# Attention kernel: sums applied to the result at the end, copies of the turned probabilities shared by two engines, projections every third unit

## The chip, the cores and the metric

The kernel runs on one core of a Trainium2 chip. The metric is the device time of one execution in microseconds (us), from the median of three runs. TensorE (PE in the profile) multiplies matrices, VectorE (DVE), ScalarE (ACT) and GpSimd (POOL) work element by element, and SyncE (SP) only starts transfers here.

## What is computed

One transformer block in float32: a layer norm, causal attention with 16 heads of 64, a second norm, and a layer of 8 experts of which each token uses 2. The change lies in the attention. Cut to that part, for 4 batches of 1024 tokens:

```python
k, v = split((x @ w_kv_down) @ w_kv_up); q = x @ w_q
att = einsum('bqhd,bkhd->bhqk', q, k) * 64**-0.5
att = where(causal, att, -inf)
att = softmax(att, axis=-1)          # exp(att - row max) / row sum
y = einsum('bhqk,bkhd->bqhd', att, v)
y @ w_out
```

## The kernel before

`block_kernel` runs stages one after the other, with a barrier between them: `setup` (small tables and the modulation rows), `before` (first norm, latent and values), `attend`, `after` (output projection, second norm, choice of experts), `plan`, `experts`, `combine`.

`attend` goes over 32 pairs of heads (4 batches times 8 pairs), n = 0 to 31. A pair has 16 units: unit u is head u % 2 of the pair and query block i = u // 2 of 128 queries, with i + 1 key blocks under the causal mask, so units grow from 128 to 1024 keys wide. A unit goes through this chain:

- PE `score` (L631): the scores into `a_ps`, two matmuls for each chunk of keys (`a_ka`, `a_kb`), since a float32 is kept as a high and a low part.
- DVE `maximum` (L748): scale, mask and row maximum, `a_s` and `a_nmax`.
- ACT `exponent` (L699): exp and row sums, `a_p` and `a_rsum`.
- DVE `normalise` (L756, L758): reciprocal of the sums, and `a_p` times it.
- PE `turn` (L642): transposes of `a_p` in rounds of up to 4 blocks into `a_pt` (two buffers).
- ACT `take` (L711): a copy of each round to `a_pT`.
- PE `values` (L654), after both heads of a query block: the product with the values into `a_py`; DVE `result` (L765) copies it to `a_yT`, and SP `store` (L586) writes the pair out.

Each engine has its own fixed order, written out by hand, in loops over u; they meet at semaphores only. PE runs `score` of unit u, `turn` of unit u - LAG, on odd u `values` of a block some units back, and at the units of `PROJECT_AT` a quarter of the next pair's projection (`project`, L618 for q and L621 for k, into the single bank `a_pp`). Each quarter is split by ACT (`part_high`, L692) and DVE (`part_low`, L740). After the second quarter SP's `lay_out` (L568) makes 4 moves of `a_q`, after the fourth 8 moves of `a_ka` and `a_kb`, 256 KB each, from one place of the on-chip memory to another. The next pair's unit 0 waits on PE for all twelve (`qk_ready`):

```python
if u == 0:
    pe.wait_ge(qk_ready[k], QK * (half(n, k) + 1))
```

PE works in order, so what stands behind that wait, the turns and values of the pair before too, waits with it.

Of the kernel before, what the change touches and what calls it, by code (L numbers as in the profile page):

```python
# [26 lines left out]
ds = bass.ds  # L27
# [84 lines left out]
def block_kernel(nc, x, wkd, wku, wq, wo, wg, gamma, beta, w1, b1, w2, b2, c, wmod, out):  # L112
    top = ExitStack()
    with top:
# [17 lines left out]
        y_d = dram("attended", [NP, P, T])  # L132
        x1_d = dram("x_after_attention", [N, C])
# [20 lines left out]
        mod_bc = sb("mod_bc", [P, B, 4, C])  # L154
# [15 lines left out]
        with ExitStack() as mem:  # L170
            hT = sb("hT", [P, KC, N], ctx=mem)
            latT = sb("latT", [P, N], ctx=mem)
            before(nc, sb, ps, sem, xf, wkd, wku, v_d, hT, latT, ident, mhalf, mod_cols)
            attend(nc, sb, ps, sem, wq, wku, v_d, y_d, hT, latT, ident, causal)
        with ExitStack() as mem:
            w_all = sb("w_all", [P, E, FC * C], ctx=mem)
            w_in = sem("w_in")
            after(nc, sb, ps, sem, xf, y_d, wo, wg, w1, w2, w_all, w_in, x1_d, h2_d, rows_d,
                  ident, mhalf, before_me, ones_bf, iota_e, base_e, mod_bc, counts, best, chosen,
                  place)  # L180
            plan(nc, sb, ps, sem, rows_d, ones_bf, counts, zeros, base_e, part, iota_t, steps,
                 tri8, best, chosen, place, gate, plan_e, plan_r, gather_at)
            experts(nc, sb, ps, sem, w1, w_all, w_in, rows_d, eo_d, b2, ident, bias1, norm_g, norm_b,
                    plan_e, plan_r)
        combine(nc, sb, sem, eo_d, x1_d, h2_d, outf, mod_bc, gate, gather_at)


def setup(nc, sb, ps, sem, v):


    with ExitStack() as mem:
# [25 lines left out]
        s_bc = sem("s_bc")  # L217

        with nc.Block() as block:
            @block.sync  # L220
            def _(sp):
                at = 0
                for src, q in ((v["gamma"], P), (v["beta"], P), (v["b1"], P), (v["c"], P)):
                    n = src.shape[0] * src.shape[1] // q
                    sp.dma_start(flat[at:at + n, :], src.rearrange("r (k p) -> (r k) p", p=q)).then_inc(s_small, DMA)
                    at += n
                sp.dma_start(wm[:, :, :], v["wmod"].rearrange("(k p) n -> p k n", p=P)).then_inc(s_load, DMA)

                sp.wait_ge(s_rowsdone, 1)
                sp.dma_start(v["mod_d"][:, :], rows[:, :]).then_inc(s_rowsout, DMA)  # L230
                sp.wait_ge(s_rowsout, DMA)
                for b in range(B):
                    sp.dma_start(v["mod_bc"][:, b, :, :].rearrange("p a c -> p (a c)"),
                                 v["mod_d"][b, 2 * C:6 * C].partition_broadcast(P)).then_inc(s_bc, DMA)
                sp.wait_ge(s_bc, B * DMA)
# [247 lines left out]
assert GROUPS == E  # L483
LAG = 3
PROJECT_AT = (2, 4, 6, 8)


def attend(nc, sb, ps, sem, wq, wku, v_d, y_d, hT, latT, ident, causal):
# [3 lines left out]
    with ExitStack() as mem:  # L492
# [11 lines left out]
        yT = sb("a_yT", [P, 2, T], ctx=mem)  # L504
        nmax = sb("a_nmax", [P, 2, UNITS], ctx=mem)
        rsum = sb("a_rsum", [P, 2, UNITS], ctx=mem)
        rinv = sb("a_rinv", [P, 2, UNITS], ctx=mem)
        spot = sb("a_spot", [P, 1], ctx=mem)
# [14 lines left out]
        inv_done = sem("a_inv_done")  # L523
        norm_done = sem("a_norm_done")
        t_done = sem("a_t_done")
        pT_ready = sem("a_pT_ready")
        pv_done = sem("a_pv_done")
        y_copied = sem("a_y_copied")
        QK = 12 * DMA

# [15 lines left out]
        def column(n):  # L546

            return (n // PAIRS) * T

        with nc.Block() as block:  # L550
            @block.sync
            def _(sp):
# [31 lines left out]
                def store(n, k):  # L584
                    sp.wait_ge(y_copied, QT * (n + 1))
                    sp.dma_start(y_d[ds(n, 1), :, :].rearrange("a p t -> (a p) t"), yT[:, k, :]).then_inc(y_out[k], DMA)  # L586

                def body(n, k):
                    last = isinstance(n, int) and n == NP - 1
                    if not last:  # L590
# [3 lines left out]
                    if not (isinstance(n, int) and n == 0):  # L594
                        store(n - 1, 1 - k)
                    if not last:
                        lay_out(n + 1, 1 - k)

# [5 lines left out]
                store(NP - 1, 1)  # L604
                for k in range(2):
                    sp.wait_ge(y_out[k], DMA * NP // 2)

            @block.tensor
            def _(pe):
                def project(n, k, r):  # L610

                    if r == 0:
                        pe.wait_ge(w_ready[k], 2 * DMA * (half(n, k) + 1))
                    need(pe, low_done, 4 * n + r)
# [7 lines left out]
                    mm.then_inc(projected, 1)  # L622

# [11 lines left out]
                def turn(n, u):  # L635

                    pe.wait_ge(norm_done, UNITS * n + u + 1)
                    for r in range(ROUNDS[u]):
                        at = FIRST_ROUND[u] + r
                        need(pe, pT_ready, NR * n + at - 1)  # L640
# [5 lines left out]
                def values(n, k, i):  # L646
# [3 lines left out]
                    pe.wait_ge(pT_ready, NR * n + FIRST_ROUND[2 * i + 2])  # L650
# [8 lines left out]
                def body(n, k):  # L659
                    first = isinstance(n, int) and n == 0  # L660
                    last = isinstance(n, int) and n == NP - 1
                    for u in range(UNITS):
# [3 lines left out]
                        elif not first:  # L666
                            turn(n - 1, UNITS + u - LAG)
                        if u % 2 == 1:
                            if u >= 5:
                                values(n, k, (u - 5) // 2)  # L670
                            elif not first:
                                values(n - 1, 1 - k, QT + (u - 5) // 2)
                        if u in PROJECT_AT and not last:
                            project(n + 1, 1 - k, PROJECT_AT.index(u))

# [3 lines left out]
                turn(NP - 1, UNITS - 3)  # L679
                turn(NP - 1, UNITS - 2)  # L680
                values(NP - 1, 1, QT - 2)
                turn(NP - 1, UNITS - 1)
                values(NP - 1, 1, QT - 1)

            @block.scalar
            def _(act):
# [15 lines left out]
                def take(n, u):  # L702

                    i, h = u // 2, u % 2
                    for r in range(ROUNDS[u]):
                        at = FIRST_ROUND[u] + r
                        act.wait_ge(t_done, NR * n + at + 1)
                        if r == 0:
                            need(act, pv_done, QT * n + i - 1)
                        blocks = min(4, BLOCKS[u] - 4 * r)  # L710
                        act.copy(probT[:, i % 2, h, 4 * r:4 * r + blocks, :].rearrange("p j c -> p (j c)"),  # L711
                                 p_t[at % 2][:, 0:blocks * P]).then_inc(pT_ready, 1)

                def body(n, k):
                    first = isinstance(n, int) and n == 0
                    last = isinstance(n, int) and n == NP - 1
                    for u in range(UNITS):
                        if u >= LAG:
                            take(n, u - LAG)
                        elif not first:  # L720
                            take(n - 1, UNITS + u - LAG)
                        exponent(n, k, u)
                        if u in PROJECT_AT and not last:
# [7 lines left out]
                take(NP - 1, UNITS - 3)  # L731
# [4 lines left out]
            def _(dve):  # L736
# [6 lines left out]
                def maximum(n, k, u):  # L743
# [3 lines left out]
                    held(dve, s_done, UNITS * n + u + 1, spot[:, :])  # L747
# [5 lines left out]
                def normalise(n, k, u):  # L753
                    w = BLOCKS[u] * P
                    dve.wait_ge(exp_done, UNITS * n + u + 1)
                    dve.reciprocal(rinv[:, k, u:u + 1], rsum[:, k, u:u + 1]).then_inc(inv_done, 1)  # L756
                    dve.wait_ge(inv_done, UNITS * n + u + 1)
                    dve.tensor_scalar(prob[:, u % 4, 0:w], prob[:, u % 4, 0:w], rinv[:, k, u:u + 1], None,  # L758
                                      ALU.mult).then_inc(norm_done, 1)
# [6 lines left out]

                def body(n, k):
                    first = isinstance(n, int) and n == 0
                    last = isinstance(n, int) and n == NP - 1
                    for u in range(UNITS):  # L770

                        if u >= 2:
                            normalise(n, k, u - 2)
                        elif not first:
                            normalise(n - 1, 1 - k, UNITS + u - 2)
                        maximum(n, k, u)
                        if u % 2 == 0:
                            if u >= 6:
                                result(n, k, u // 2 - 3)
                            elif not first:  # L780
                                result(n - 1, 1 - k, QT + u // 2 - 3)
                        if u in PROJECT_AT and not last:
                            if u == PROJECT_AT[0]:
                                dve.wait_ge(qk_ready[k], QK * (half(n, k) + 1))
                            part_low(n + 1, PROJECT_AT.index(u))
# [4 lines left out]
                normalise(NP - 1, 1, UNITS - 2)  # L790
                normalise(NP - 1, 1, UNITS - 1)
                result(NP - 1, 1, QT - 3)
                result(NP - 1, 1, QT - 2)
                result(NP - 1, 1, QT - 1)


def after(nc, sb, ps, sem, xf, y_d, wo, wg, w1, w2, w_all, w_in, x1_d, h2_d, rows_d, ident, mhalf,
          before_me, ones_bf, iota_e, base_e, mod_bc, counts, best, chosen, place):


    with ExitStack() as mem:
# [30 lines left out]
        c_w = sem("c_w")  # L832
        y_in = [sem(f"c_y_in{i}") for i in range(2)]
# [19 lines left out]
        with nc.Block() as block:  # L853
            @block.sync
            def _(sp):
                sp.dma_start(w_o[:, :, :], wo.rearrange("(a p) n -> p a n", p=P)).then_inc(c_w, DMA)
                sp.dma_start(w_g[:, :, :], wg.rearrange("(k p) n -> p k n", p=P)).then_inc(c_w, DMA)

# [110 lines left out]
            def _(dve):  # L969
                def body(g):  # L970
# [73 lines left out]
                    assert links.k == LINKS, links.k  # L1044
                rounds(dve, body, GROUPS)
# [408 lines left out]
```

## Time and profile before

| what | value |
|---|---|
| median of 3 runs | 2258.99 us (2254.34 to 2259.05) |
| the profiled execution | 2259.16 us, span 2257.5 us |
| PE busy | 1885.3 us, 84% |
| DVE busy | 1214.8 us, 54% |
| ACT busy | 937.2 us, 42% |
| POOL busy | 209.4 us, 9% |
| mean granted clock of PE | 0.926 of full speed |

The span runs from the first to the last instruction. PE busy counts modelled ends of pipelined matmuls, so a busy PE is not a PE at its peak. The attention lies between 165 and 1334 us of the span.

### The profile page before, as it was taken

To read this page: it belongs to the slowest core of one execution; us is meant where nothing else is said; L and a number is where in the kernel's file an instruction comes from. 1 tells how busy PE (TensorE), PEld (TensorE's weight loads), DVE (VectorE), ACT (ScalarE), POOL (GpSimd) and SP (SyncE) were. 2 spreads that over 40 slices of the span, in tenths; PEclk is the share of its full clock that TensorE was granted. 3 is DMA by queue.
4 is the path that set the end of the run, shared out by engine and by line. 5 is a ranking of instruction groups with operands and counts; after the bars stand their busy time and mean duration, and the time that the engine had idled before them with its cause. 6 is when DMAs were issued, how large, how long until landed. Compare 5 with 4: busy or idle time off the path is not lost. (4 is left out here: it accounts for less than half of the span.)

```text
span 2257.5 us, 46308 instructions
## 1 busy us (share of the span) xinstructions
PE 1885.3 (84%) x13452; PEld 1498.3 (66%) x13453; DVE 1214.8 (54%) x4170; ACT 937.2 (42%) x2280; POOL 209.4 (9%) x268
## 2 busy tenths in 40 slices
PE   3776999999999999999999977775299999999900
PEld 1334776777767677776777766664299999999800
DVE  2434676676767767677676735554233333333236
ACT  0324676776767777676776740000011111111100
POOL 0000000000000000000000002333200000000065
PEclk7988999999999999999999988887599999999955
DMA  3445445464544545445464426664355555555355
GB/s 97 186 178 131 120 116 131 104 154 113 121 121 112 146 111 132 118 115 135 104 149 117 114 85 205 205 204 139 122 185 184 180 175 181 186 184 178 129 194 180
DMA packets 183453, 329.73 MB, mean 146 GB/s; under 512 B 16044, under 2 KB 124820, under 8 KB 183288
## 3 DMA queue, kind: packets, MB, share of 16 engines
q1 hardware_dynamic: 169256, 297.93, 45.5%
q0 software_dynamic: 9936, 27.15, 3.4%
q10 hardware_dynamic: 4224, 4.19, 0.6%
q8 instruction: 19, 0.31, 0.1%
q14 instruction: 18, 0.15, 0.0%
HBM read 163.64 MB, written 64.91 MB: 101 GB/s over the span
## 5 line engine op out<-in xcount | busy, mean ns | idle before, releaser
L699 ACT ACTIVATE a_p<-a_s,a_nmax 128x640 f32<-128x640 f32 (+7 forms) x512 | 399.0, 779 | 224.4 <-DVE a_nmax L748 175.4
L748 DVE CUSTOM_DVE_ANT_0 a_s<-a_ps,causal 128x640 f32<-128x640 f32 (+7 forms) x512 | 385.5, 753 | 103.9 <-issue 80.0
L642 PE MATMUL a_pt<-ident,a_p 128*128 128x128 f32 x2304 | 348.8, 276 | 49.4 <-DVE a_p L758 43.3
L711 ACT COPY a_pT<-a_pt 128x512 f32<-128x512 f32 (+3 forms) x768 | 339.1, 476 | 79.8 <-PE a_pt L642 75.2
L631 PE MATMUL a_ps<-a_ka,a_q 128*128 128x512 f32 (+2 forms) x768 | 355.3, 463 | 15.9 <-DMA a_kb<-a_low 13.0
L642 PEld LDWEIGHTS a_pt<-ident,a_p 128*128 128x128 f32 x2304 | 264.9, 140 | 107.9 <-DVE a_p L758 70.0
L654 PE MATMUL a_py<-a_pT,a_v 128*64 128x128 f32 x4608 | 308.1, 278 | 1.5 <-ACT a_pT L711 0.7
L758 DVE TENSOR_SCALAR a_p<-a_p,a_rinv 128x640 f32<-128x640 f32 (+7 forms) x512 | 266.4, 520 | 18.2
L654 PEld LDWEIGHTS a_py<-a_pT,a_v 128*64 128x64 f32 x4608 | 246.4, 136 | 44.8 <-issue 34.5
L1237 PEld LDWEIGHTS e_ph<-e_xT,e_w 128*128 128x128 f32 x2272 | 266.1, 193 | 7.3 <-issue 2.6
L1237 PE MATMUL e_ph<-e_xT,e_w 128*128 128x128 f32 x2272 | 266.7, 276 | 3.2 <-DMA e_w<-in_L_ffn_W_dram 2.2
L1276 ACT ACTIVATE e_hT<-e_ph,channels 128x128 f32<-128x128 f32 x284 | 81.0, 368 | 449.5 <-PE e_ph L1237 449.5
L631 PE MATMUL a_ps<-a_kb,a_q 128*128 128x512 f32 (+2 forms) x768 | 261.7, 348 | 0.0
L1248 PE MATMUL e_po<-w_all,e_hT 128*128 x1136 | 257.1, 380 | 0.8 <-DVE e_yo L1296 0.8
L1248 PEld LDWEIGHTS e_po<-w_all,e_hT 128*128 128x128 f32 x1136 | 210.6, 190 | 26.6 <-issue 1.2
L631 PEld LDWEIGHTS a_ps<-a_ka,a_q 128*128 128x128 f32 x768 | 144.7, 188 | 109.4 <-issue 47.9
L740 DVE TENSOR_TENSOR a_low<-a_pp,a_high 128x512 fp32r<-128x512 f32 x128 | 88.5, 691 | 224.0 <-ACT a_high L692 224.0
L1289 DVE TENSOR_SCALAR e_xT<-e_px,channels 128x128 f32<-128x128 f32 x142 | 51.8, 406 | 242.7 <-PE e_px L1226 242.7
L631 PEld LDWEIGHTS a_ps<-a_kb,a_q 128*128 128x128 f32 x768 | 145.9, 190 | 41.1 <-issue 29.7
L919 PE MATMUL c_po<-c_wo,c_y 128*128 128x256 f32 x512 | 141.5, 443 | 34.2 <-DVE c_x L1005 21.7
L919 PEld LDWEIGHTS c_po<-c_wo,c_y 128*128 128x128 f32 x512 | 113.8, 226 | 56.7 <-DVE c_x L1005 21.2
L894 POOL TENSOR_TENSOR c_rstd<-c_ve,mhalf 128x4 f32<-128x4 f32 x16 | 16.4, 1022 | 1271.9 <-DVE c_ve L995 1271.7
(158 smaller groups left out, 1523.7 us busy)
## 6 DMA issues: line engine op xcount, KB each, us to landing
e_w<-in_L_ffn_W_dram SPq DMA_DIRECT2D x71, 1024.0 KB, 5.0
values<-b_v SPq DMA_DIRECT2D x32, 512.0 KB, 2.6
a_v<-values SPq DMA_DIRECT2D x32, 512.0 KB, 4.4
a_q<-a_high SPq DMA_DIRECT2D x64, 256.0 KB, 4.4
a_q<-a_low SPq DMA_DIRECT2D x64, 256.0 KB, 4.9
a_ka<-a_high SPq DMA_DIRECT2D x64, 256.0 KB, 3.7
a_ka<-a_low SPq DMA_DIRECT2D x64, 256.0 KB, 4.5
a_kb<-a_high SPq DMA_DIRECT2D x64, 256.0 KB, 4.8
```

The costliest lines, as they stand in the source:

```text
L631: mm = pe.matmul(p_s[h][:, at:at + w], q_s[k][:, h, i * P:(i + 1) * P], keys[:, h, at:at + w], start=(part == 0), stop=(part == 1))
L642: mm = pe.transpose(p_t[at % 2][:, (j % 4) * P:(j % 4 + 1) * P], prob[:, u % 4, j * P:(j + 1) * P], ident[:, :])
L654: mm = pe.matmul(p_y[h * D:(h + 1) * D, 0:P], vals[:, k, j, h * D:(h + 1) * D], probT[:, i % 2, h, j, :], start=(j == 0), stop=(j == i), s ...
L699: act.activation(prob[:, u % 4, 0:w], scor[:, u % 2, 0:w], ACT.Exp, scale=-1.0, bias=nmax[:, k, u:u + 1], accum_out=rsum[:, k, u:u + 1]).t ...
L711: act.copy(probT[:, i % 2, h, 4 * r:4 * r + blocks, :].rearrange("p j c -> p (j c)"), p_t[at % 2][:, 0:blocks * P]).then_inc(pT_ready, 1)
L740: dve.tensor_tensor(low[:, r // 2, col], p_p[:, :], high[:, r // 2, col].bitcast(F32), ALU.subtract).then_inc(low_done, 1)
L748: dve.tensor_tensor_reduce(out=scor[:, h, 0:w], in0=p_s[h][:, 0:w], in1=causal[:, T - w:T], scale=-SCALE, scalar=3e38, op0=ALU.add, op1=AL ...
L758: dve.tensor_scalar(prob[:, u % 4, 0:w], prob[:, u % 4, 0:w], rinv[:, k, u:u + 1], None, ALU.mult).then_inc(norm_done, 1)
L919: mm = pe.matmul(p_o[:, j * C:(j + 1) * C], y_t[:, j // 2, a, (j % 2) * P:(j % 2 + 1) * P], w_o[:, a, :], start=(a == 0), stop=(a == PAIRS ...
L1237: mm = pe.matmul(p_h[k][:, f * P:(f + 1) * P], w1_t[:, k, c, f * P:(f + 1) * P], xT[:, c, :], start=(c == 0), stop=(c == KC - 1))
L1248: mm = pe.matmul(p_o[:, 0:C], hT[:, k, f, :], w_all[:, ds(e, 1), f * C:(f + 1) * C].rearrange("p a n -> p (a n)"), start=(f == 0), stop=(f ...
L1276: act.activation(hT[:, k, f, :], p_h[k][:, f * P:(f + 1) * P], ACT.Relu, bias=bias1[:, ds(e, 1), f], scale=1.0).then_inc(hT_lo, 1)
```

## The change

- `normalise` goes. Turns read the unscaled exponentials. The reciprocals of all 16 sums of a pair are taken at once by DVE (`invert`, at u = 3 of the next pair), turned by PE (`turn_scales`, at u = 13), copied by DVE (`keep_scales`, u = 14), written out by SP and read back spread over the partitions (`spread_scales`, one write and two reads), and POOL multiplies the pair's result by them and stores it, in place of SP.
- `take` of the odd units from 5 on goes to DVE, 10 of a pair's 24 rounds.
- `LAG` goes from 3 to 2; `values` keep their place.
- `PROJECT_AT` goes from units 2, 4, 6, 8 to 1, 4, 7, 10. `part_low` runs at the end of the DVE's next unit, behind its `maximum` and `take`, instead of at the end of the same unit.
- DVE's `result` stands ahead of `maximum`.
- The four broadcast loads of `mod_bc` go from the end of `setup` to the start of `after`, behind two weight loads and ahead of the loads of the attention's result.

```diff
-LAG = 3
-PROJECT_AT = (2, 4, 6, 8)
+BY_DVE = [u % 2 == 1 and u >= 4 for u, r in ROUND_OF]
+LAG = 2
+VALUES_LAG = 2
+PROJECT_AT = (1, 4, 7, 10)
+SCALES_AT = 13
...
+                def spread_scales(n):
+                    sp.wait_ge(invT_copied, n + 1)
+                    sp.dma_start(r_d[ds(n, 1), :, :].rearrange("a u q -> (a u) q"), rinvT[:, :]).then_inc(scales_out, DMA)
+                    sp.wait_ge(scales_out, DMA * (n + 1))
+                    need(sp, scaled, n)
+                    for h in range(2):
+                        rows = r_d[ds(n, 1), :, :].rearrange("a (i h) q -> a h i q", h=2)[:, h, :, :]
+                        sp.dma_start(scales[h * D:(h + 1) * D, :].rearrange("p (i q) -> p i q", q=P),
+                                     rows.broadcast_to([D, QT, P])).then_inc(scales_in, DMA)
...
+            @block.gpsimd
+            def _(pool):
+                def body(n, k):
+                    pool.wait_ge(y_copied, QT * (n + 1))
+                    pool.wait_ge(scales_in, 2 * DMA * (n + 1))
+                    pool.tensor_tensor(yT[:, k, :], yT[:, k, :], scales[:, :], ALU.mult).then_inc(scaled, 1)
+                    pool.wait_ge(scaled, n + 1)
+                    pool.dma_start(y_d[ds(n, 1), :, :].rearrange("a p t -> (a p) t"), yT[:, k, :]).then_inc(y_out[k], DMA)
...
-                    pe.wait_ge(norm_done, UNITS * n + u + 1)
+                    pe.wait_ge(exp_done, UNITS * n + u + 1)
...
                 def body(n, k):
                     for u in range(UNITS):
-                        if u >= 2:
-                            normalise(n, k, u - 2)
-                        elif not first:
-                            normalise(n - 1, 1 - k, UNITS + u - 2)
+                        if u % 2 == 0:
+                            i = (u - 2 - LAG - VALUES_LAG) // 2
+                            if i >= 0:
+                                result(n, k, i)
+                            elif not is_first(n):
+                                result(n - 1, 1 - k, QT + i)
                         maximum(n, k, u)
...
+                        if u >= LAG:
+                            take(n, u - LAG)
+                        elif not is_first(n):
+                            take(n - 1, UNITS + u - LAG)
+                        if u - 1 in PROJECT_AT and not is_last(n):
+                            if u - 1 == PROJECT_AT[0]:
+                                dve.wait_ge(qk_ready[k], QK * (half(n, k) + 1))
+                            part_low(n + 1, PROJECT_AT.index(u - 1))
```

On DVE, in the second pair, before: the fourth low part (`a_low`) stands behind unit 8's maximum (the first ISA row of 128x640).

```order
L748 ISA a_s,a_nmax<-a_ps,causal 128x640
L748 ISA a_nmax 128x1
L765 COPY a_yT<-a_py 128x128
L740 TENSOR_TENSOR a_low<-a_pp,a_high 128x512
L756 RECIPROCAL a_rinv<-a_rsum 128x1
L758 TENSOR_SCALAR a_p<-a_p,a_rinv 128x512
L748 ISA a_s,a_nmax<-a_ps,causal 128x640
```

The same place of the changed kernel, from unit 10's maximum (the first row) on; the second row of 128x768 is unit 11's.

```order
L795 ISA a_s,a_nmax<-a_ps,causal 128x768
L795 ISA a_nmax 128x1
L795 ISA a_s,a_nmax<-a_ps,causal 128x768
L795 ISA a_nmax 128x1
L810 COPY a_pT<-a_pt 128x512
L810 COPY a_pT<-a_pt 128x128
L786 TENSOR_TENSOR a_low<-a_pp,a_high 128x512
```

The fourth low part now comes three units later, behind unit 11's maximum and two copies of unit 9.

On PE, before, the fourth projection (`a_pp`) stands in unit 8, with the scores of unit 8 above it and those of unit 9 under it.

```order
L631 MATMUL a_ps<-a_ka,a_q 128x512
L631 MATMUL a_ps<-a_kb,a_q 128x512
L631 MATMUL a_ps<-a_ka,a_q 128x256
L631 MATMUL a_ps<-a_kb,a_q 128x256
L642 MATMUL a_pt<-ident,a_p 128x128 x3
L621 MATMUL a_pp<-latT,a_wk 128x512
L631 MATMUL a_ps<-a_ka,a_q 128x512
```

In the changed kernel it stands in unit 10, behind the turn of unit 8 (5 blocks), and unit 11 follows with its scores, the turn of unit 9 and the values of block 3.

```order
L686 MATMUL a_pt<-ident,a_p 128x128 x5
L654 MATMUL a_pp<-latT,a_wk 128x512
L671 MATMUL a_ps<-a_ka,a_q 128x512
L671 MATMUL a_ps<-a_kb,a_q 128x512
L671 MATMUL a_ps<-a_ka,a_q 128x256
L671 MATMUL a_ps<-a_kb,a_q 128x256
L686 MATMUL a_pt<-ident,a_p 128x128 x5
L700 MATMUL a_py<-a_pT,a_v 64x128 x8
```

So the last projection, and with it the eight moves of keys, moved two units back on PE, while the first use of what they bring, the next pair's unit 0, stayed.

## Rows read from the trace of the kernel before

**Rows 1.** The head of the page.

```profile
span 2257.5 us, 46308 instructions
...
```

**Rows 2.** 100 us of attention: busy PE, PEld, DVE, ACT, POOL; clock; DMA share, GB/s.

```profile
...
700.00:800.00 100.00, 95.19 (x776) 71.78 (x774) 72.59 (x260) 72.53 (x171) 0.00 (x0) 1.00 0.52 132
...
```

**Rows 3.** PE's waits, 210 to 1350 us: total us, times, longest.

```profile
...
PE a_pt L642 <- DVE a_p L758: 41.2, 91, 0.6
...
```

**Rows 4.** Timeline, units 6 to 8: start, us, work [idle before, releaser].

```profile
...
702.77 0.44 PE L642 MATMUL a_pt<-ident,a_p 128*128 128x128 f32 x2 [0.26 <-DVE a_p L758]
...
705.70 0.69 DVE L740 TENSOR_TENSOR a_low<-a_pp,a_high 128x512 fp32r<-128x512 f32 x1 [1.15 <-ACT a_high L692]
...
706.97 0.55 PE L642 MATMUL a_pt<-ident,a_p 128*128 128x128 f32 x3 [0.64 <-DVE a_p L758]
...
707.35 1.02 PE L621 MATMUL a_pp<-latT,a_wk 128*128 x2
...
```

**Rows 5.** Groups by line, attention: count, busy us, mean ns.

```profile
...
L758 DVE TENSOR_SCALAR a_p<-a_p,a_rinv 128x512 f32<-128x512 f32 (+1 forms) x505 | 263.8, 522 | 18.0
...
```

**Rows 6.** Groups by line and form, 40 to 200 us: a DVE copy from PSUM.

```profile
...
L423 DVE COPY b_v<-b_pv 128x512 f32<-128x512 f32 x32 | 22.1, 690 | 23.2 <-PE b_pv L455 14.4 <-DMA values<-b_v 8.4
...
```

**Rows 7.** Timeline of SP's transfers, from one pair to the second after it.

```profile
...
698.92 0.40 SPq L562 DMA_DIRECT2D a_v<-values  x1
...
711.06 0.46 SPq L568 DMA_DIRECT2D a_ka<-a_high  x1
...
717.27 1.14 SPq L568 DMA_DIRECT2D a_kb<-a_low  x1
...
770.10 0.40 SPq L562 DMA_DIRECT2D a_v<-values  x1
...
```

**Rows 8.** Timeline of the first pair: last low part, first score.

```profile
...
181.02 0.69 DVE L740 TENSOR_TENSOR a_low<-a_pp,a_high 128x512 fp32r<-128x512 f32 x1 [2.78 <-ACT a_high L692]
...
193.40 0.58 PE L631 MATMUL a_ps<-a_ka,a_q 128*128 128x256 f32 x1 [13.04 <-DMA a_kb<-a_low]
...
```

**Rows 9.** Timeline of PE: units 10 and 12, then 0 of the next pair.

```profile
...
710.25 0.50 PE L631 MATMUL a_ps<-a_ka,a_q 128*128 128x512 f32 x1
...
711.68 0.66 PE L642 MATMUL a_pt<-ident,a_p 128*128 128x128 f32 x4 [0.46 <-DVE a_p L758]
...
715.21 0.50 PE L631 MATMUL a_ps<-a_ka,a_q 128*128 128x512 f32 x1
...
724.41 0.39 PE L631 MATMUL a_ps<-a_ka,a_q 128*128 128x256 f32 x1
...
```

**Rows 10.** Timeline of DVE: unit 10's maximum.

```profile
...
712.96 0.95 DVE L748 CUSTOM_DVE_ANT_0 a_s<-a_ps,causal 128x768 f32<-128x768 f32 x1
...
```

**Rows 11.** Timeline of PE in the later stage: 32 matmuls behind a pause.

```profile
...
1387.29 7.17 PE L919 MATMUL c_po<-c_wo,c_y 128*128 128x256 f32 x32 [3.14 <-DVE c_x L1005]
```

**Rows 12.** The same stage, another pause of equal length.

```profile
...
1448.09 10.05 PE L919 MATMUL c_po<-c_wo,c_y 128*128 128x256 f32 x32 [3.14 <-DVE c_x L1005]
```

**Rows 13.** Busy and granted clock behind those two pauses; columns as in rows 2.

```profile
...
1387.29:1394.10 6.81, 6.81 (x32) 6.00 (x32) 1.94 (x10) 0.00 (x0) 5.57 (x6) 1.00 1.02 328
...
1448.09:1453.90 5.81, 5.81 (x14) 4.59 (x15) 1.94 (x10) 0.00 (x0) 4.59 (x5) 0.50 1.04 351
...
```

**Rows 14.** Timeline of SP and PE at the end of setup.

```profile
...
25.58 0.26 SPq L230 DMA_DIRECT2D mod_rows<-rows  x1
27.64 1.77 SPq L233 DMA_DIRECT2D mod_bc<-mod_rows  x4
36.63 0.38 SPq L361 DMA_DIRECT2D b_wkd<-in_L_attn_w_kv_down_dram  x1
...
```

**Rows 15.** Timeline at the end of the attention.

```profile
...
1328.81 1.97 PE L654 MATMUL a_py<-a_pT,a_v 128*64 128x128 f32 x32 [0.73 <-ACT a_pT L711]
...
1331.14 0.34 SPq L586 DMA_DIRECT2D attended<-a_yT  x1
1334.24 0.40 SPq L856 DMA_DIRECT2D c_wo<-in_L_attn_w_out_dram  x1
...
```

More of the change, by code:

```diff
@@ L593, in body @@
                         load_weights(n + 2, k)
-                    if not (isinstance(n, int) and n == 0):
-                        store(n - 1, 1 - k)
-                    if not last:
+                    if not is_last(n):
                         lay_out(n + 1, 1 - k)
+                    if not is_first(n):
+                        spread_scales(n - 1)
                 load_weights(0, 0)
@@ L622, in project, with turn_scales @@
                     mm.then_inc(projected, 1)
+                def turn_scales(n):
+                    if not (isinstance(n, int) and n >= NP - 2):
+                        pe.wait_ge(low_done, 4 * (n + 3))
+                    pe.wait_ge(inv_done, n + 1)
+                    pe.transpose(p_p[0:UNITS, 0:P], rinv[:, :], ident[:, :]).then_inc(invT_done, 1)
                 def score(n, k, u):
@@ L665, in body @@
                             turn(n, u - LAG)
-                        elif not first:
+                        elif not is_first(n):
                             turn(n - 1, UNITS + u - LAG)
                         if u % 2 == 1:
[L669 to L673, printed above, removed]
+                            i = (u - 1 - LAG - VALUES_LAG) // 2
+                            if i >= 0:
+                                values(n, k, i)
+                            elif not is_first(n):
+                                values(n - 1, 1 - k, QT + i)
+                        if u in PROJECT_AT and not is_last(n):
                             project(n + 1, 1 - k, PROJECT_AT.index(u))
+                        if u == SCALES_AT and not is_first(n):
+                            turn_scales(n - 1)
                 for r in range(4):
@@ L719, in body @@
                             take(n, u - LAG)
-                        elif not first:
+                        elif not is_first(n):
                             take(n - 1, UNITS + u - LAG)
                         exponent(n, k, u)
-                        if u in PROJECT_AT and not last:
+                        if u in PROJECT_AT and not is_last(n):
                             if u == PROJECT_AT[0]:
@@ L751, in maximum, with take @@
                                              accum_out=nmax[:, k, u:u + 1]).then_inc(max_done, 1)
[L753 to L759, printed above, removed]
+                def take(n, u):
+                    i, h = u // 2, u % 2
+                    for r in range(ROUNDS[u]):
+                        at = FIRST_ROUND[u] + r
+                        if not BY_DVE[at]:
+                            continue
+                        dve.wait_ge(t_done, NR * n + at + 1)
+                        need(dve, pv_done, QT * n + i - 1)
+                        blocks = min(4, BLOCKS[u] - 4 * r)
+                        dve.tensor_copy(probT[:, i % 2, h, 4 * r:4 * r + blocks, :].rearrange("p j c -> p (j c)"),
+                                        p_t[at % 2][:, 0:blocks * P]).then_inc(pT_dve, 1)
                 def result(n, k, i):
@@ L787, in _ @@
+                        if u == 3 and not is_first(n):
+                            invert(n - 1, 1 - k)
+                        if u == SCALES_AT + 1 and not is_first(n):
+                            keep_scales(n - 1)
                 for r in range(4):
@@ L857, in _ @@
                 sp.dma_start(w_g[:, :, :], wg.rearrange("(k p) n -> p k n", p=P)).then_inc(c_w, DMA)
+                for b in range(B):
+                    sp.dma_start(mod_bc[:, b, :, :].rearrange("p a c -> p (a c)"),
+                                 mod_d[b, 2 * C:6 * C].partition_broadcast(P)).then_inc(bc_in, DMA)
                 def load(g):
```

133 lines of the change are left out of this document (75 added, 58 removed).

## The prediction, made before the changed kernel was timed

> **What bounds the kernel now.** I read the page for the whole span [rows 1], then the busy time of a stretch of the attention [rows 2]. The reader is to see PE busy 95% at full granted clock, while DVE and ACT are at 73% each. So PE sets the pace, and only what makes PE wait counts. The list of PE's waits [rows 3] then names one large one: turns that wait for the normalised probabilities, 41.2 us in 91 waits. The timeline shows why [rows 4]: in the units with a projection DVE stands idle until ACT has made the high part (1.15 us ahead of the low part at 705.70), so `normalise` behind it is late, and PE idles 0.26 us in unit 6 and 0.64 us in unit 8.
>
> The other thing to look at does not wait today. A pair takes (770.10 - 698.92) / 2 = 35.59 us [rows 7]. Its last low part is done just ahead of the first move of keys at 711.06, the eighth move is issued 6.2 us later [rows 7], and the next pair's unit 0 starts at 724.41 [rows 9]. How long these moves need is seen where nothing hides them, in the first pair: from the end of the fourth low part (181.02 + 0.69) to the first score at 193.40 are 11.69 us, and PE's wait there ends with the last `a_kb` [rows 8]. So the steady pairs have 724.41 - 711.06 = 13.35 us for something that takes 11.7. The spare is 1.7 us a pair.
>
> **The normalisation.** DVE loses 263.8 us of multiplications [rows 5] and as many reciprocals, and turns no longer wait for them. What PE can win per pair are the waits of units 6, 8 and 10, 0.26, 0.64 and 0.46 us [rows 4, 9], and some 0.2 us of pipeline refill at each, about 1.2 us up to unit 9 and 0.7 behind it. With LAG 2 a turn of unit u - 2 follows the score of unit u. Unit u - 2's maximum (0.95 us at 768 keys [rows 10]) and exponential (the same within 0.2 us, an estimate) run during two PE units of 1.5 to 3 us, so I cost the shorter lag at nothing; the cover is the score, turn and values of unit u - 1. If it failed, some of the 41.2 us would stay.
>
> **Copies on DVE.** A 512 wide copy from PSUM takes DVE 0.69 us [rows 6]. Ten a pair, some narrower, are about 6 us, less than what `normalise` frees (263.8 / 32 = 8.2 us). DVE stays under PE in sum, but two of them (unit 9's, 0.69 and about 0.25) now stand ahead of the last low part.
>
> **Projections.** PE's work is the same, but the last quarter goes from unit 8 to unit 10, and its low part from there to the end of DVE's unit 11. Count from PE's start of unit 10:
> - Unit 10: score 0.8 (it ends at 711.68 - 0.46 - 710.25 = 0.97 [rows 9], the next work overlaps its tail), turn of 5 blocks 0.5, projection 0.85 (1.02 less its tail [rows 4]). Unit 11 starts at 2.15.
> - Its score ends at 3.1, its maximum 0.95 later, then the copies 0.69 and 0.25, then the low part 0.69 [rows 4, 6, 10]. These sum to 5.7; consecutive DVE instructions overlap a little, I take 5.5.
> - The eight moves and their landing: 11.69 [rows 8]. The keys are there at 17.2.
> - PE, if nothing held it: unit 11 about 2.35 (score 0.8, turn 0.5, values 1.0), units 12 to 15 as now, 724.41 - 715.21 = 9.20 [rows 9], and 0.4 for two more blocks and the turn of the scales. Unit 0 could start at 14.1.
>
> So PE comes 3.1 us too early, and since it works in order, the turns and values of units 14 and 15 wait too. The wait that was hidden becomes the longest of the pair.
>
> The other part of the period, unit 0 to unit 10, takes 35.59 - 14.16 = 21.4 us now. It loses one projection quarter (0.85), three blocks of turns by the lag (0.3) and the waits (1.2): 19.1 us. The new period is 19.1 + 17.2 = 36.3 us, 0.7 longer. There are 31 such periods: +22 us. The uncertain terms (waits won, DVE's overlaps, small new waits in units 5 to 9, where PE's units get as short as 0.9 us) move the period by -0.4 to +0.5 us: +9 to +37 us.
>
> **The clock.** A pause of 3.1 us in PE, 31 times, is new. The later stage has such pauses of 2.9 to 3.1 us, seven of them, and behind three of them the granted clock was 0.50, PE's lower level of 1.2 GHz, and behind four 1.00 [rows 13]; of the two rows there, four pauses were like the first and three like the second. The same 32 matmuls took 7.17 us behind the one and 10.05 us behind the other [rows 11, 12]: 2.88 us. Nothing in the attention of before shows this, as PE never pauses for long there. Bounds are 0 and 31 x 2.88 = +89 us; the rate of the rows gives 31 x 3/7 x 2.88 = +38 us, which I take, since the pause has the same length.
>
> The Trainium skill speaks against this change: "TensorE: Matmul & The Clock Gate", section "HAM oscillation — how this bites in real kernels", tells of a kernel whose every tile starts with a cold clock because a transfer wait recurs in each. By that rule the term would be the upper bound, and the sum some 2373 us; the rows of this case bear it out for three pauses of seven.
>
> **Scales.** One turn a pair is in the sum. The write and two reads stand in SP's queue behind the eight moves and ahead of the next values' load, which waits for unit 3 anyway; that wait is their cover, and the 13 us from there to the values' first use. POOL is idle in the attention [rows 2], so its multiplication is hidden, with two pairs of time until the buffer is written again. At the end nothing hides them: today the stage ends 3.1 us after the store's issue at 1331.14 [rows 15]. New in that chain are a write of the scales (as `mod_rows`, 2.1 us to the next issue [rows 14]), their reads (about 3, an estimate from 3.1) and the multiplication (1 to 2 us, an estimate: nothing like it is in the trace), less 2.0 us that run beside the last values [rows 15]. Together +4.5 us (bounds +1 and +8).
>
> **Broadcast loads.** `setup` waits for them from 27.64 to 36.63 [rows 14]; without them it ends about 8.7 us earlier. In `after` they stand ahead of the attention's result in the queue, and PE waits there for just that. The delay is between their issue, 1.8 us, and all of 8.7 us; since the queue is then full of large loads I take 7. Net -1.7 us (bounds -7 and 0).
>
> **Sum.** Against the profiled execution, 2259.16 us, which is the median of the three runs (2258.99) within 0.2 us: 22 + 38 + 4.5 - 1.7 = +63, so **2322 us**.
>
> **The rivals.**
> - The forecast: unit 0 waits for the keys, and some of the pauses take the clock down. 2290 to 2350 us. Chance 0.46.
> - The pauses never take the clock down (four of seven did not, and the work ahead of them is denser here): 2259 + 22 + 3 = 2284, within 2262 to 2290. Chance 0.17.
> - Every pause takes it down, 2373 us, 2350 to 2390. Chance 0.13.
> - Not slower: the keys are there in time. This decides once the low part is done 0.7 us earlier or the moves take 0.7 us less than I count; with no wait left at all PE alone sets the period, 19.1 + 14.1 = 33.2 us, and the kernel gains 31 x 2.4 - 3 = 71 us: 2188. For it speaks that a gain of PE's old waits (41.2 us and refills) is certain, and that my 5.5 us are a sum of six terms. Against it: 3.1 us are missing, and the 6.2 us between first and last issue are the same in the steady pairs as in the first. A mixed case, with a wait too short to bother the clock, lies at 2200 to 2254. Chance 0.20.
> - DVE or ACT hold PE up in units 5 to 9, where the units are short. It needs 0.7 us a pair to be seen, and PE's pause at unit 0 stays whole, as the moves then start later too: 31 x 0.7 = 22 us on top of the forecast, 2344. Its chance is within those above; 0.04 goes to a result within 0.2% by such parts cancelling.
>
> Faster by over 0.2%: 0.20. Within 0.2%, 4.5 us, about what a measurement of this kernel can tell from no change: 0.04. Slower: 0.76. The range leaves out the lower half of the faster case and the end of the upper one: 2225 to 2375 us. The forecast's own range is 2290 to 2350.
>
> **What the profile after would show.** PE's waits: hardly any for `a_pt`, and one for `a_kb` on `a_low`, about 31 times and near 3 us each. The period of `a_v` issues: 37 to 38 us. From the fourth low part to the next unit 0: 11.7 us. The granted clock in the attention: below 1.00, with drops behind unit 0's start. DVE 10 to 15% less busy there. `setup` 9 us shorter, `after`'s first matmul some 7 us later behind its stage's start. The prediction is wrong if the wait on `a_kb` is absent or under a microsecond, which could come from a low part that is done sooner, and its clock term alone is wrong if the clock stays at 1.00 in spite of such waits.

## The result: 2.6% slower, by the wait that was forecast

The changed kernel takes 2316.85 us (median of 4 runs, 2311.59 to 2319.93) against 2258.83 us for the kernel before: a ratio of 1.0259, 95% interval 1.0234 to 1.0284. The forecast was 2322 us. The profiled execution took 2314.54 us, 55.4 more than the 2259.16 of before.

The page after: its head, the busy time of each engine, and the granted clock in 40 slices.

```profile
span 2312.6 us, 46424 instructions
...
PE 1890.2 (82%) x13484; PEld 1541.2 (67%) x13485; DVE 1102.3 (48%) x3530; ACT 804.1 (35%) x1960; POOL 303.7 (13%) x332
...
PEclk8988999999999999999999987888599999999955
...
```

PE has the same work as before (1885.3 us then) in a longer span [rows 1], and the 40 slices don't show where it waits. VectorE lost 112 us of work and ScalarE 133, and the kernel is slower all the same. The list of PE's waits in the attention says why (engine, line, what it waited for: total us, times, longest).

```profile
...
PE a_ps L671 <- DMA a_kb<-a_low: 96.2, 31, 3.7
PE c_po L990 <- DMA c_y<-attended: 30.4, 1, 30.4
...
```

The 41.2 us of waits for normalised probabilities [rows 3] are gone. In their place stand 31 waits for the keys, 3.1 us each. The transfers of one pair on SP, as in [rows 7]:

```profile
...
710.60 0.39 SPq L578 DMA_DIRECT2D a_v<-values  x1
...
725.57 0.46 SPq L584 DMA_DIRECT2D a_ka<-a_high  x1
...
731.84 1.14 SPq L584 DMA_DIRECT2D a_kb<-a_low  x1
...
747.98 0.38 SPq L578 DMA_DIRECT2D a_v<-values  x1
...
```

From the first move of keys to the eighth are 6.3 us, as before. The timeline of PE, from a unit 0 to unit 10 of the same pair, as in [rows 9]:

```profile
...
737.23 0.38 PE L671 MATMUL a_ps<-a_ka,a_q 128*128 128x256 f32 x1 [3.08 <-DMA a_kb<-a_low]
...
757.55 0.50 PE L671 MATMUL a_ps<-a_ka,a_q 128*128 128x512 f32 x1
...
```

The timeline of DVE behind it: unit 11's maximum, two copies, the last low part [rows 10]:

```profile
...
760.68 0.95 DVE L795 CUSTOM_DVE_ANT_0 a_s<-a_ps,causal 128x768 f32<-128x768 f32 x1 [1.14 <-issue]
...
761.55 0.88 DVE L810 COPY a_pT<-a_pt 128x512 f32<-128x512 f32 x2
762.35 0.68 DVE L786 TENSOR_TENSOR a_low<-a_pp,a_high 128x512 fp32r<-128x512 f32 x1
...
```

And the timeline of PE at the next two unit 0s:

```profile
...
774.66 0.38 PE L671 MATMUL a_ps<-a_ka,a_q 128*128 128x256 f32 x1 [3.01 <-DMA a_kb<-a_low]
...
810.69 0.58 PE L671 MATMUL a_ps<-a_ka,a_q 128*128 128x256 f32 x1 [3.05 <-DMA a_kb<-a_low]
...
```

The low part ends at 763.03, 5.5 us behind the start of unit 10 at 757.55. Unit 0 follows at 774.66, 11.6 us later. Before, it ended 0.8 us behind the start of unit 10 at 710.25 [rows 9], as its row in the timeline of DVE shows:

```profile
...
710.34 0.69 DVE L740 TENSOR_TENSOR a_low<-a_pp,a_high 128x512 fp32r<-128x512 f32 x1 [1.25 <-ACT a_high L692]
...
```

The next thing to see is that the pair from 737.23 to 774.66 takes 37.4 us and the one from 774.66 to 810.69 only 36.0. The stretches of 3.3 us that begin 1.7 us behind the two unit 0s (start:end, length, busy PE, PEld, DVE, ACT, POOL, granted clock, DMA share, GB/s):

```profile
...
738.90:742.20 3.30, 3.29 (x22) 2.96 (x24) 1.67 (x5) 1.22 (x5) 0.00 (x0) 0.52 0.68 159
776.30:779.60 3.30, 3.26 (x37) 2.64 (x38) 1.88 (x6) 1.25 (x5) 0.00 (x0) 1.00 0.62 155
...
```

The first ran at 0.52 of full speed, so almost wholly at the lower of the clock's two levels, 1.2 GHz, the second at 2.4 GHz. Of the 31 pauses, 28 have such a drop behind them, all but the first 3.4 us long. The three pairs without one take 36.03 to 36.08 us, the steady pairs with one 37.30 in the mean, so a drop costs 37.30 - 36.05 = 1.25 us. (The expectations below say 27 and 1.27, a first count.)

The timeline of SP at the end of `setup`, as in [rows 14]:

```profile
...
26.20 0.26 SPq L231 DMA_DIRECT2D mod_rows<-rows  x1
28.68 0.41 SPq L358 DMA_DIRECT2D b_wkd<-in_L_attn_w_kv_down_dram  x1
...
```

And the timeline at the end of the attention, as in [rows 15]:

```profile
...
1366.23 1.97 PE L700 MATMUL a_py<-a_pT,a_v 128*64 128x128 f32 x32 [0.88 <-issue]
...
1368.20 1.28 SPq L608 DMA_DIRECT2D a_scales<-row_scales  x2
...
1374.40 2.33 POOL L633 TENSOR_TENSOR a_yT<-a_yT,a_scales 128x1024 f32<-128x1024 f32 x1 [5.39 <-DMA a_scales<-row_scales]
1377.02 0.59 POOL L635 DMA_DIRECT2D attended<-a_yT  x1 [0.30 <-POOL a_yT L633]
1383.51 0.41 SPq L924 DMA_DIRECT2D c_wo<-in_L_attn_w_out_dram  x1
...
1384.59 2.20 SPq L927 DMA_DIRECT2D mod_bc<-mod_rows  x4
...
1398.56 16.88 PE L990 MATMUL c_po<-c_wo,c_y 128*128 128x256 f32 x64 [30.36 <-DMA c_y<-attended]
...
```

`setup` no longer waits. But from the last value at 1368.20 to the next stage's first load are 15.3 us, where it was 3.5 [rows 15], and that stage's first matmul comes 15.05 us behind that load. The list below sums it up, each number a difference of the two profiled executions:

| part | us |
|---|---|
| up to the first score, 193.40 to 181.05 | -12.3 |
| 31 pairs, 35.50 to 37.13 us from unit 0 to unit 0 | +50.6 |
| last pair, to its last value | -0.9 |
| from there to the next stage's first load | +11.9 |
| from there to its first matmul | +6.0 |
| sum | +55.3 |

The 31 pairs count the first one too, which is short in both kernels (32.54 and 32.90 us), as no turns of an earlier pair stand in it. A steady pair of before takes 35.59 us from unit 0 to unit 0. The part ahead of the attention varies by itself: up to the first score the four traced kernels with the loads in `setup` took 193.40 to 197.52 us and the eight without 181.05 to 187.50, though what runs there is the same within each group.

### The profile page after: what moved, and what is told of

Its sections match the earlier page's. It is cut to its first block and busy times, and to the rows that moved or that the text cites. A ratio compares the mean times of both kernels' runs of the same rounds, so it can differ in the third digit from the quotient of the medians.

```text
span 2312.6 us, 46424 instructions
## 1 busy us (share of the span) xinstructions
PE 1890.2 (82%) x13484; PEld 1541.2 (67%) x13485; DVE 1102.3 (48%) x3530; ACT 804.1 (35%) x1960; POOL 303.7 (13%) x332
## 5 line engine op out<-in xcount | busy, mean ns | idle before, releaser
L686 PE MATMUL a_pt<-ident,a_p 128*128 128x128 f32 x2304 | 369.7, 293 | 0.4
L686 PEld LDWEIGHTS a_pt<-ident,a_p 128*128 128x128 f32 x2304 | 302.0, 151 | 25.3 <-ACT a_pT L760 2.2
L700 PE MATMUL a_py<-a_pT,a_v 128*64 128x128 f32 x4608 | 313.8, 282 | 0.9 <-issue 0.9
L760 ACT COPY a_pT<-a_pt 128x512 f32<-128x512 f32 (+3 forms) x448 | 193.7, 457 | 277.3 <-PE a_pt L686 276.8
L700 PEld LDWEIGHTS a_py<-a_pT,a_v 128*64 128x64 f32 x4608 | 252.1, 139 | 46.5 <-issue 45.9
L633 POOL TENSOR_TENSOR a_yT<-a_yT,a_scales 128x1024 f32<-128x1024 f32 x32 | 74.9, 2342 | 1132.1 <-DMA a_scales<-row_scales 1132.1
L810 DVE COPY a_pT<-a_pt 128x512 f32<-128x512 f32 (+1 forms) x320 | 180.3, 592 | 20.0 <-PE a_pt L686 19.6
L740 ACT CAST a_high<-a_pp 128x512 fp32r<-128x512 f32 x128 | 75.1, 587 | 181.5 <-PE a_pp L651 159.0
```

What stands on the lines that cost most here:

```text
L686: mm = pe.transpose(p_t[at % 2][:, (j % 4) * P:(j % 4 + 1) * P], prob[:, u % 4, j * P:(j + 1) * P], ident[:, :])
L700: mm = pe.matmul(p_y[h * D:(h + 1) * D, 0:P], vals[:, k, j, h * D:(h + 1) * D], probT[:, i % 2, h, j, :], start=(j == 0), stop=(j == i), s ...
L740: act.copy(high[:, r // 2, (r % 2) * 512:(r % 2 + 1) * 512], p_p[:, :]).then_inc(high_done, 1)
L810: dve.tensor_copy(probT[:, i % 2, h, 4 * r:4 * r + blocks, :].rearrange("p j c -> p (j c)"), p_t[at % 2][:, 0:blocks * P]).then_inc(pT_dve, 1)
```

## Experiments

**Projections earlier** (e1_early).

```diff
-PROJECT_AT = (1, 4, 7, 10)
+PROJECT_AT = (1, 3, 6, 8)
```

> The changed kernel with the four projections at units 1, 3, 6, 8 in place of 1, 4, 7, 10; nothing else differs. In the changed kernel a pair takes 37.13 us in the mean, 36.05 where the clock stays up, and PE waits 3.0 us for the keys at unit 0. Theory A (the keys come late, since the last low part is made in unit 11): it is now made in unit 9, some 4.5 us sooner, which is more than the 3.0 us missing; no wait on a_kb, granted clock 1.00 in the attention, a pair 33.0 to 33.6 us, total 2314 - 31 x 3.7 = 2200 us (2190 to 2215). Theory B (DVE and ACT or the new copies set the pace, and the wait only stands where it is seen): PE waits turn up in other places, a pair stays above 35 us, total above 2250 us. A mixed case, with new waits for low parts in units 5 to 9, gives 34 to 34.5 us and 2215 to 2235 us.

2191.64 us, ratio to before 0.9698 (0.9680 to 0.9715). One line turns a loss of 2.6% into a gain of 3.0%. All of PE's waits between 200 and 1240 us:

```profile
...
PE a_py L700 <- DVE a_yT L817: 2.6, 2, 1.8
PE a_pp L654 <- DVE a_low L786: 0.5, 1, 0.5
```

The engines over 100 us, columns as in [rows 2]:

```profile
...
700.00:800.00 100.00, 99.76 (x838) 77.39 (x840) 65.66 (x218) 63.05 (x152) 8.80 (x6) 1.00 0.60 149
...
```

No wait for the keys, PE busy 99.8% at full clock, a steady pair 33.09 us. Theory A holds with its number; of the mixed case nothing is seen but one wait of 0.5 us for a low part.

**A filled pause** (e2_fill). Behind unit 15's work PE turns the identity 24 times into the idle bank of the projections; nothing reads it.

```diff
+                        if u == UNITS - 1 and not is_last(n):
+                            pe.wait_ge(low_done, 4 * (n + 2))
+                            need(pe, invT_copied, n)
+                            for _ in range(FILL):
+                                pe.transpose(p_p[:, 0:P], ident[:, :], ident[:, :])
```

> The changed kernel with 24 transposes of the identity (2.6 us of PE work that nothing reads) at the end of every pair but the last, where PE pauses 3.0 us for the keys; the keys come no sooner. Theory A (the pause is what takes the clock down, and each drop costs 1.27 us, the difference of the pairs of 37.3 and of 36.05 us): no drops, each pair 36.05 us, total 2314 - 27 x 1.27 = 2280 us (2275 to 2288). Theory B (the clock falls for another reason, as the load of the transfers at that time): drops stay, total 2312 to 2320. Theory C (PE's pace sets the pair, not the keys): 31 x 2.6 us more, about 2390 us.

2287.05 us (2285.25 to 2290.82), 30 less than the changed kernel. PE's waits:

```profile
...
PE a_ps L672 <- DMA a_kb<-a_low: 9.1, 29, 1.0
...
```

The engines and the clock over 100 us, columns as in [rows 2]:

```profile
...
700.00:800.00 100.00, 98.98 (x825) 78.48 (x823) 61.11 (x203) 60.00 (x140) 5.90 (x4) 1.00 0.58 140
...
```

The 24 turns take 2.8 us. With 0.3 us of wait left the clock never fell in the attention, and most pairs took 36.0 us, as the pairs without a drop did. So the keys alone set the pair, and the pause is what took the clock down. More work in PE made the kernel faster.

**Low part ahead of the copies** (e3_low_first). The block with `part_low` stands above `take` in DVE's unit:

```diff
                         maximum(n, k, u)
+                        if u - 1 in PROJECT_AT and not is_last(n):
+                            part_low(n + 1, PROJECT_AT.index(u - 1))
                         if u >= LAG:
                             take(n, u - LAG)
...
-                            part_low(n + 1, PROJECT_AT.index(u - 1))
```

> The changed kernel with part_low ahead of DVE's copies of turned rounds in a unit, in place of behind them. The last low part ends 0.85 us sooner. Theory A: keys 0.85 us sooner, PE's wait 2.2 us, a pair with the clock up 35.2 us; with a drop as often as now, 31 x 0.85 = 26 us less, 2288 us; if the shorter pause takes the clock down more seldom, down to 2255 us. Theory B (DVE's copies gate the turns, not the keys): the copies now come later, so the total stays or rises above 2314 us.

2278.38 us, 38 less. Two pauses in a row:

```profile
...
687.79 0.38 PE L671 MATMUL a_ps<-a_ka,a_q 128*128 128x256 f32 x1 [2.22 <-DMA a_kb<-a_low]
...
723.03 0.38 PE L671 MATMUL a_ps<-a_ka,a_q 128*128 128x256 f32 x1 [2.26 <-DMA a_kb<-a_low]
...
```

The pause is 2.24 us, 0.8 shorter, as the copies had cost (761.55 to 762.35 above). From unit 0 to unit 0 the pairs now alternate between 35.2 and 36.5 us: a drop behind every other pause, 17 in all, 1.25 us each. The saving is 31 x 0.8 = 25 us of waiting and 11 x 1.25 = 14 us of fewer drops.

**One unit earlier** (e4_nine).

```diff
-PROJECT_AT = (1, 4, 7, 10)
+PROJECT_AT = (1, 4, 7, 9)
```

> The changed kernel with the last projection at unit 9 in place of 10 (1, 4, 7, 9), a step between the changed kernel (wait 3.0 us a pair) and projections at 1, 3, 6, 8 (no wait, a pair 33.14 us). The last low part is then made at the end of DVE's unit 10, 2.5 us behind PE's start of unit 10 in place of 5.5, and PE needs 13.3 us from there to the next unit 0 in place of 14.1: 2.5 + 11.7 - 13.3 = 0.9 us missing. Theory A: a wait of 0.9 us on a_kb in each pair, the clock stays up, a pair 34.1 us, 2191.6 + 31 x 0.95 = 2221 us. If only the missing of the keys counted and not its length, it would lie near the changed kernel's 2315 us; if one unit is enough, at 2192 us.

2218.5 us. PE's waits, 200 to 1240 us:

```profile
...
PE a_ps L671 <- DMA a_kb<-a_low: 26.7, 30, 1.4
...
```

0.89 us each, no drop in the attention, a pair 33.97 us. That is the third point of a row: 3.1 us missing, 0.9 us, none.

**The places alone, on the kernel before** (b2_places).

```diff
-PROJECT_AT = (2, 4, 6, 8)
+PROJECT_AT = (1, 4, 7, 10)
```

> The kernel before with one part of the change alone: projections at units 1, 4, 7, 10 in place of 2, 4, 6, 8, low parts in the same unit. Theory A: the last low part comes two units (some 5 us) later, the spare of 1.7 us is used up and 2 to 3 us are missing, with pauses and drops of the clock as in the changed kernel; a pair 36 to 37.5 us, total 2272 to 2318 us. Theory B (the loss of the changed kernel comes from its copies, scales or lag): 2250 to 2262 us, no wait on a_kb.

2342.24 us, ratio 1.0363 (1.0344 to 1.0382): slower than the changed kernel, and above the expected range. PE's waits, 200 to 1240 us:

```profile
...
PE a_ps L631 <- DMA a_kb<-a_low: 40.0, 27, 2.0
PE a_pt L642 <- ACT a_pT L711: 28.9, 67, 0.5
PE a_pt L642 <- DVE a_p L758: 20.3, 56, 1.5
PE a_py L654 <- DVE a_yT L765: 12.6, 55, 0.4
```

The wait for the keys is there, but shorter, 1.5 us, and the clock fell behind only 2 of them. A steady pair takes 38.2 us, 2.6 more than before, of which 1.5 are this wait. Most of the rest stands in the list: per pair 0.8 us for DVE's `a_p` in place of 1.3, 1.1 for ACT's copies in place of 0.1, and 0.5 for `a_yT`, which is new. DVE still stands idle for the high part of every quarter, now in units that are longer; b5_both below takes that away, and these waits fall from 62 to 12 us in the same window. I had forecast only the lateness of the keys and not what the old blocking does from the new places.

**The low part alone, on the kernel before** (b1_low_later).

```diff
-                        if u in PROJECT_AT and not last:
-                            if u == PROJECT_AT[0]:
+                        if u - 1 in PROJECT_AT and not last:
+                            if u - 1 == PROJECT_AT[0]:
                                 dve.wait_ge(qk_ready[k], QK * (half(n, k) + 1))
-                            part_low(n + 1, PROJECT_AT.index(u))
+                            part_low(n + 1, PROJECT_AT.index(u - 1))
```

> The kernel before with one part of the change alone: part_low runs at the end of DVE's next unit, in place of the same unit. The projections stay at units 2, 4, 6, 8, and so does the normalisation. If the projection's high part, for which DVE stood idle, was what made the normalised probabilities late, PE's 41.2 us of waits for them go, a pair takes 34.2 to 35 us, total 2215 to 2240 us, and the keys are still in time. If the multiplication itself was what PE waited for, the total stays within 10 us of 2259 us.

2175.89 us, ratio 0.9636 (0.9621 to 0.9651): more than expected, and less than any other variant so far. PE's waits:

```profile
...
PE a_pt L642 <- ACT a_pT L711: 3.3, 17, 0.2
PE a_pp L618 <- DVE a_low L740: 0.7, 1, 0.7
PE a_ps L631 <- DMA a_kb<-a_low: 0.5, 1, 0.5
...
```

The engines over 100 us, columns as in [rows 2]:

```profile
...
700.00:800.00 100.00, 99.50 (x833) 77.41 (x834) 77.02 (x279) 77.19 (x183) 0.00 (x0) 1.00 0.53 134
...
```

A steady pair takes 33.03 us, with the normalisation in place and DVE at 77%. The expectation had counted the listed waits, 41.2 / 31 = 1.3 us a pair; the gain is 35.59 - 33.03 = 2.56. In the same 100 us PE now executes 833 matmuls, where [rows 2] has 776: 7% more, though the busy share rises by 4.5% only. Part of the old waiting stood in the busy time.

**Both parts on the kernel before** (b5_both): the edits of b1_low_later and b2_places together.

> The kernel before with two parts of the change, late places (1, 4, 7, 10) and low parts one unit later; normalisation, copies, lag and scales as before. If these two alone make the changed kernel's loss, the keys are some 3 us late in each pair, with a pause on a_kb and drops of the clock: a pair 36.0 to 37.5 us, the total 2280 to 2320 us (the changed kernel: 2316.9). If the loss needs the copies or the lag too, the wait is under 2 us, the clock stays up and the total is under 2260 us.

2324.8 us, ratio 1.0274 (1.0249 to 1.0300), close to the changed kernel. PE's waits, 200 to 1240 us:

```profile
...
PE a_ps L631 <- DMA a_kb<-a_low: 71.4, 27, 3.4
...
```

2.6 us each, with a drop behind every one, a steady pair 37.56 us. The loss needs neither the normalisation, nor the copies, nor the lag.

**The broadcast loads alone** (b3_bc): the part of the change that moves the loads of `mod_bc`, on the kernel before.

```diff
-                for b in range(B):
-                    sp.dma_start(v["mod_bc"][:, b, :, :]...).then_inc(s_bc, DMA)
-                sp.wait_ge(s_bc, B * DMA)
...
                 sp.dma_start(w_g[:, :, :], ...).then_inc(c_w, DMA)
+                for b in range(B):
+                    sp.dma_start(mod_bc[:, b, :, :]...).then_inc(bc_in, DMA)
```

> The kernel before with one part of the change alone: the four broadcast loads of mod_bc stand at the start of the stage after the attention in place of the end of setup. The prediction had 8.7 us won and 7 lost, -1.7. In the changed kernel's trace the first score comes 12.3 us sooner and the later stage's first matmul 6.0 us later behind its first load. If both belong to this edit, the total is 6 us less than before, 2253 us. If the first matmul's delay is hidden or doubled by what follows, -12 to 0.

2255.75 us, ratio 0.9994 (0.9985 to 1.0003): no difference that this can tell. In its trace the first score comes 12.1 us sooner, and the wait for the result's load grows from 12.5 to 18.5 us. The expected -6 lies just outside the interval (-3.4 to +0.7 us); what took the other 4 us is not settled. The profiled execution took 2254.02 us, and the eleven spread from 2252.80 to 2258.57, so single traces can't tell it.

**The ends** (v1_ends): on top of e1_early, the loads of `mod_bc` behind `load(0)`, and the last pair stored by SP.

```diff
+                load(0)
                 for b in range(B):
                     sp.dma_start(mod_bc[:, b, :, :]...).then_inc(bc_in, DMA)
-                load(0)
...
                 spread_scales(NP - 1)
+                sp.wait_ge(scaled, NP)
+                sp.dma_start(y_d[NP - 1:NP, :, :]..., yT[:, 1, :]).then_inc(y_last, DMA)
+                sp.wait_ge(y_last, DMA)
```

> The changed kernel with the projections at units 1, 3, 6, 8 (2191.6 us so far), the four broadcast loads behind the first loads of the attention's result, and the last pair's result stored by SP in place of POOL. In the changed kernel the stage's end took 15.3 us from the last value against 3.5 before, of which 6.5 from POOL's store to the next stage, where SP's took 3.1; and the first matmul came 15.0 us behind the stage's first load, against 9.1. Expected: 3.4 us from the store and 6 us from the loads, 2182 us, if DVE's first use of the loads is not what waits then; else 2186 to 2190.

2186.69 us (2179.22 to 2189.11), 5 less than e1_early where 9.4 were expected; the runs spread too much to tell. In the traces the wait for the result's load fell from 31.0 to 21.6 us, the spans by 2.6 us only; 3.0 us of the difference stand ahead of the attention, where the two kernels are alike (first score at 185.57 against 182.57). The total is inconclusive. What the trace does show is SP's store: 3.5 us from its issue to the next stage's first load, where POOL's took 6.5.

**The best of both** (v2_best): the edit of b1_low_later, and the broadcast loads behind `load(0)`.

> The kernel before with two parts of the change: low parts at the end of DVE's next unit (alone 2175.9 us), and the broadcast loads of mod_bc taken out of setup, here behind the first loads of the attention's result and not ahead of them. Ahead of them the move won 1.4 us in all: the first score came 12 us sooner and the later stage's first matmul 6 us later, and some was lost behind it. Behind them those 6 us should come back: 2168 us (2164 to 2172). If DVE's first use of mod_bc waits as long as the matmuls did, 2174 to 2176.

2168.79 us (2166.11 to 2172.07), ratio to before 0.9601 (0.9583 to 0.9618), as expected. It is the fastest kernel here, 4.0% under before and 6.4% under the changed one.

## Why the prediction was right, and where not

**The bound and the late keys: right.** Low part at +5.5 us behind unit 10 (measured 5.5), moves and landing 11.69 us (measured 11.6 to 11.7), PE's pause 3.1 us (3.1), 31 times. e1_early, e3_low_first and e4_nine show it as a cause. In the fifteenth pair of each trace the low part ends 5.5 us behind the start of unit 10 in the changed kernel, and 4.7 in e3_low_first, 2.9 in e4_nine and 0.9 in e1_early. From there to the next unit 0 are 11.7 us in the three kernels in which PE waits and 12.4 in e1_early, where the wait is gone. It could be told from before because the spare of 1.7 us was a number that could be read, from a place where nothing hides the moves.

**The period: right within 0.25 us.** Forecast 36.3 us without the clock, measured 36.03 to 36.08, against 35.59 before: the term is 31 x 0.46 = +14 us where I had +22.

**The clock: the sum right by luck, both factors off.** I had 13 drops of 2.88 us, 38 us. There were 28 of 1.25 us, 35 us: twice as many at less than half the price. The rate of three in seven and the price came from 32 equal matmuls behind pauses of the same length, but there the lower clock lasted 6.8 us in all three cases and here 3.4. e2_fill gives the term by itself: 30 us in the medians, 35.7 in the 31 pairs of the two traces. The rule of the Trainium skill ("TensorE: Matmul & The Clock Gate", section "HAM oscillation — how this bites in real kernels"), a cold start behind every wait for a transfer, was nearer in how often, 28 of 31, and would have been far off with the price taken from [rows 11, 12], 89 us. e3_low_first and e4_nine add that a pause of 2.24 us took the clock down every other time, and one of 0.9 us never; b2_places has pauses of 1.5 us, and a drop behind 2 of 31.

**The waits won: the price was too low.** I gave the removal of the waits 1.9 us a pair, 1.2 up to unit 9 and 0.7 behind it. b1_low_later wins 2.56. In the changed kernel it doesn't show, since the second part is swallowed by the wait for the keys.

**The normalisation, the copies, the lag: at nothing in a pair, as costed.** e1_early, with all of them, has 33.09 us a steady pair, b1_low_later, with none, 33.03, and PE is busy over 99% in both. They free DVE and ACT, which were at 73% (now 59 and 57%), but once DVE no longer stands idle for the high part, these two don't set the pace. What they would bring without that step, no run shows. What they cost lies at the end of the attention.

**The end: the one term outside its bounds.** +4.5 us (at most +8) was the forecast, +11.9 the result. The write of the scales was right (1.9 us), the multiplication 2.33 us where I had 1 to 2, but the two spread reads took 6.2 us from issue to POOL's start, where I had 3, and POOL's store 6.5 us to the next stage's load where I had left SP's 3.1. I priced both transfers by one of another kind. The parts vary: in e1_early the write took 3.7 us and the reads 5.1, nearly the same in sum.

**The broadcast loads.** -8.7 and +7 were the forecast, -12.3 and +6.0 the traces, -1.7 and -1.4 +/- 2 the sums: b3_bc. Of the -12.3, 8.6 are the wait itself (28.68 - 26.20 against 36.63 - 25.58 [rows 14]); the rest came behind it, up to the first score. It lies within what this part varies by from trace to trace: the means of the two groups of kernels named above are 10.9 us apart.

**The total: 5 us above the median, 8 above the profiled execution, in part by luck.** In the forecast's +63 us the period is 8 us too high, the broadcast loads are 5, the clock is 3, and the end is 7 too low, so about half of the misses cancel.

**The rival of the other side** ("the keys are there in time", 2188 us) describes e1_early, 2191.6 us, by what it needed: the low part earlier.

## What to carry to other kernels

When work is moved later on one engine, ask first what is produced by its last piece and how long that takes to reach its next use; read that time where nothing hides it, and compare it with the spare. An engine with idle time can still set the pace, when it stands in its fixed order and waits for another engine: moving that wait on DVE by a unit was worth 3.6%, and all of the normalisation's rework added nothing to a pair on top of it. And try parts of a change alone: here one part won 81 us by itself and another, on top of it, lost 149.

## What was new about the hardware

- The same pause of PE costs twice: 3.1 us of waiting, and 1.25 us lost at 1.2 GHz behind it, in 28 of 31 cases. 2.8 us of useless turns in each pause brought 30 us back.
- The two reads that spread 16 rows of 512 bytes over the partitions were there 6.2 us behind the first one's issue at the end of the changed kernel, and 5.1 in e1_early.
- From the issue of the last store to the next stage's first load are 6.5 us when POOL issues it and 3.1 to 3.5 when SP does (before, v1_ends).
- POOL multiplied 128x1024 float32 in 2.33 us, and neither that nor its store slowed DVE or PE to be seen: in e1_early PE was busy 99.8% beside it, and the copies of `a_yT` that DVE made during a multiplication took 0.29 us, as the others.
